# The scratch for the lists of GpSimd's transfers, 16 KB or 32 KB a partition

## The edit

The program is built with a scratch of 32768 bytes a partition for the lists of transfers that GpSimd writes, where the size was not given before (16 KB). To make room, the two buffers `hid_n_sb` of the prologue are now views of `held_sb`.

```diff
-        hid_n_sb = [sb(f"hid_n_sb{i}", [P, GB * NP]) for i in range(2)]
...
         held_sb = [sb(f"held_sb{i}", [P, SC]) for i in range(2)]
+        hid_n_sb = [held_sb[i][:, 0:GB * NP] for i in range(2)]
...
-    nc = _bacc.Bacc("TRN2", target_bir_lowering=False, num_devices=1)
+    nc = _bacc.Bacc("TRN2", target_bir_lowering=False, num_devices=1, dynamic_dma_scratch_size=32768)
```

## The computation

```
def _L0_gnn_ref(x, edge_attr, ...):
    x_t = _mlp2(x, W1n, b1n, W2n, b2n)
    e_t = _mlp2(edge_attr, W1e, b1e, W2e, b2e)
    msgs = x_t[src] * e_t * dp_scale
    aggregated = jax.ops.segment_sum(msgs, dst, num_segments=num_nodes)
    out = x + aggregated * res_w
    ...
    return (out - mu) * jax.lax.rsqrt(var + EPS) * gamma + beta

def _L1_gnn_ref(x, edge_index, W1, b1, W2, b2):
    x_i = x[dst]
    x_j = x[src]
    edge_features = jnp.concatenate([x_i, x_j - x_i], axis=-1)
    h = jax.nn.relu(edge_features @ W1 + b1)
    edge_messages = h @ W2 + b2
    out = jax.ops.segment_max(edge_messages, dst, num_segments=x.shape[0])
    return jnp.where(jnp.isfinite(out), out, jnp.zeros_like(out))

x = x + _L0_gnn_ref(relu(layernorm(x)), ...)
x = x + _L1_gnn_ref(relu(layernorm(x)), ...)
```

## The kernel as it stood

| what | value |
|---|---|
| median of three runs | 8587.62 us |
| the profiled execution, its own time | 8588.22 us |
| its span | 8586.1 us |
| PE busy | 5341.2 us (62%) |
| DVE busy | 3588.2 us (42%) |
| ACT busy | 1768.0 us (21%) |
| POOL busy | 6309.8 us (73%), 6572 instructions |
| the queue of GpSimd's transfers (q0) | 214592 packets, 215.35 MB, 12.3% of 16 engines |
| the chain that ended last | POOL 60%, issue 27%, DMA 5%, PE 5%, DVE 2% |

### One profiled run, no edit

How to read it: one execution, slowest core, us unless ns; L and a number is a source line. 1 busy time by engine, 2 the same in 40 slices (tenths; PEclk the granted TensorE clock), 3 DMA queues, 4 the chain that set the end, 5 groups by cost and what they waited for, 6 DMA issues and landing times.

```text
span 8586.1 us, 80134 instructions
## 1 busy us (share of the span) xinstructions
PE 5341.2 (62%) x15268; PEld 2661.4 (31%) x15268; DVE 3588.2 (42%) x4605; ACT 1768.0 (21%) x2866; POOL 6309.8 (73%) x6572
## 2 busy tenths in 40 slices
PE   6777777777777777777325555555555555555551
PEld 3333333333333333333212222222222222222220
DVE  5544454544444454455623333333333333333333
ACT  2111111111111111111102222222222222222220
POOL 2777777777777777777777777777777777777777
PEclk9999999999999999999855555555555555555555
DMA  2333333333333333333112222222222222222221
GB/s 75 92 90 90 90 91 91 92 90 90 90 90 92 91 92 90 90 90 91 43 42 78 77 80 77 78 77 79 79 77 78 77 79 79 78 77 78 78 79 43
DMA packets 480577, 695.77 MB, mean 81 GB/s; under 512 B 147672, under 2 KB 149364, under 8 KB 480304
## 3 DMA queue, kind: packets, MB, share of 16 engines
q1 hardware_dynamic: 265390, 480.09, 16.5%
q0 software_dynamic: 214592, 215.35, 12.3%
q10 hardware_dynamic: 578, 0.13, 0.0%
HBM read 373.59 MB, written 321.09 MB: 81 GB/s over the span
## 4 chain that ended last, share of the span: by engine, by line
POOL 60%; issue 27%; DMA 5%; PE 5%; DVE 2%; POOLq 1%; ACT 0%; ACTq 0%; DVEq 0%; SPq 0%
POOL got_sb L383 56%; DMA got_sb<-node_table,idx_sb 5%; PE psum L595 3%; POOL agg_sb L396 2%; POOL agg_sb L411 1%; POOL first_rows L404 1%; PE psum L575 0%; POOLq L192 0%; DVE idx_sb L817 0%; PE psum L564 0%; PE psum L591 0%; DMA b2n_row<-in_b2n 0%; DVE msg_sb L838 0%; DVE h_sb L751 0%; DVE sq_sb L753 0%
## 5 line engine op out<-in xcount | busy, mean ns | idle before, releaser
L383 POOL DMA_INDIRECT got_sb<-node_table,idx_sb x6256 | 5921.4, 947 | 2141.8 <-issue 1943.1
L595 PE MATMUL psum<-ident,got_sb 128*128 128x128 f32 x3128 | 870.7, 434 | 2130.6 <-DMA got_sb<-node_table,idx_sb 2130.6
L595 PEld LDWEIGHTS psum<-ident,got_sb 128*128 128x128 f32 x3128 | 559.8, 217 | 2807.7 <-issue 1476.3
L620 PE MATMUL psum<-hid_sb,W2e_sb 128*128 128x512 f32 x782 | 810.6, 1139 | 603.9 <-DVE hid_sb L763 603.9
L951 DVE TENSOR_TENSOR_SCAN held_sb<-psum,held_sb,eT_sb 128x512 f32<-128x512 f32 x390 | 500.1, 1282 | 1039.5 <-ACT eT_sb L523 1039.5
L958 DVE TENSOR_TENSOR hid_sb<-held_sb,psum 128x512 f32<-128x512 f32 x391 | 269.0, 688 | 1357.6 <-PE psum L595 1357.6
L595 PE MATMUL psum<-ident,run_sb 128*128 128x128 f32 x3128 | 829.5, 421 | 2.1 <-DVE run_sb L970 2.1
L616 PE MATMUL psum<-attr_sb,W1e_sb 64*128 64x512 f32 x782 | 809.8, 1137 | 4.9 <-DMA attr_sb<-in_attr_streams 4.9
L718 PE MATMUL psum<-act_sb,W_sb 128*128 128x512 f32 x782 | 748.7, 1061 | 0.1
L468 ACT ACTIVATE rows_sb<-psum 128x512 f32<-128x512 f32 x782 | 459.9, 588 | 1325.3 <-PE psum L595 1325.3
L529 ACT ACTIVATE act_sb<-hid_sb 128x512 f32<-128x512 f32 x391 | 246.0, 629 | 2184.7 <-DVE hid_sb L958 2184.7
(11 more groups left out here) (125 smaller groups left out, 3913.8 us busy)
## 6 DMA issues: line engine op xcount, KB each, us to landing
scan_rows<-rows_sb SPq DMA_DIRECT2D x782, 256.0 KB, 2.3
got_sb<-node_table,idx_sb POOLq DMA_INDIRECT x6256, 2.4
first_rows<-zeros SPq DMA_DIRECT2D x391, 256.0 KB, 2.1
held_in<-first_rows SPq DMA_DIRECT2D x391, 256.0 KB, 2.6
attr_sb<-in_attr_streams SPq DMA_DIRECT2D x391, 128.0 KB, 2.6
seg_sb<-same_row SPq DMA_DIRECT2D x1564, 1.0 KB
node_table<-agg_sb SPq DMA_DIRECT2D x10, 560.0 KB
agg_sb<-scan_rows,last_idx POOLq DMA_INDIRECT x200, 2.8
```

Source lines behind the costliest of these rows:

```text
L383: pool.indirect_dma_start(got_sb[k][:, (2 * j + s) * D:(2 * j + s + 1) * D], None, table, bass.IndirectOffsetOnAxis(ap=idx_sb[k][:, s * J ...
L595: last = pe.transpose(bank[b][:, j * P:(j + 1) * P], rows(j), ident[:, :])
L620: pe.matmul(bank[1][:, :], W2e_sb[:, :], hid_sb[:, :], start=True, stop=True).then_inc(e_mm, 1)
```

## A guess before measuring

GpSimd's issue of the gathers was taken to bound the kernel. Halving the stops to 29 at 2.0 us saves 58 us, with nothing added: 8587.6 - 58 is 8530, taken as 8532 us, range 8515 to 8588 us.

## Timing with the edit

Faster: a run takes 1.2% less time than it did.

The changed kernel takes 8486.85 us (median of four runs, 8485.04 to 8491.73) against 8587.72 us before; the ratio is 0.9883, with a 95% interval of 0.9871 to 0.9895. That is 100.9 us less, where 56 had been forecast. The profiled execution of the changed kernel took 8491.73 us, with a span of 8489.7 us.

The account below looks back on a forecast made before the run.

Parts of the forecast that it names:

- What bounds the kernel: GpSimd's issue of gathers, one every 1.25 us, sets the time; TensorE waits 2130.6 us for the fetched rows.
- the breaks in the rhythm: Among GpSimd's gathers, gaps of 1.96 us instead of 0.30, 112 gathers apart, read as the 16 KB used once through.
- The price of a stop: In GpSimd's gathers, 1.66 us of longer gap plus 0.31 us of slower gather, about 2.0 us each.
- the 58: Stops expected with 16 KB: 6256 gathers and 300 other indirect transfers, one stop every 112, 116 us in all.
- How many stops are left: With 32 KB, one stop every 224 indirect transfers, about 29 at the same price, so 58 us go.
- the period of 112: Gathers counted between two long gaps of GpSimd, at 432.92 and 574.97 us, from 142.05 us at 1.25 us each.
- a stop as long as the scratch is large: GpSimd's stops halve in number but cost twice as much; time stays at 8587 us (within 0.2%: chance 0.17).
- a stop that counts loop turns: GpSimd's stops follow a count of gathers or loop turns, not the scratch; 8587 us (within 0.2%: chance 0.17).

## Afterwards

### Why the prediction was right in its direction and too small

The forecast was 8532 us, and 8486.85 us was measured, under the range. The main cause: with 16 KB the scratch filled one gather behind the end of a tile of eight, time after time, and each time GpSimd stopped; with 32 KB, by the room that a gather takes, it fills three behind, and all 54 stops are gone, which took 102.9 us from the two rows of gathers. The prediction had half of the stops left.

**What bounds the kernel.** It was said that GpSimd's row of gathers sets the time, so that whatever goes from it goes from the end. That held: 102.9 us went from the two rows of gathers, and 96.4 us from the span.

**That the breaks in the rhythm are GpSimd getting room back in its scratch.** This held. With the scratch back at 16384 bytes, the buffers shared as in the changed kernel and a pad in place of the missing 16 KB, the 54 stops and the time of before were back (8581.1 us against 8581.3). In the scatter of the first rows, 100 transfers between the layers, the stops come every 19, 39 and 49 transfers for 8, 16 and 20 KB, and with 32 KB there is one, behind the 78th.

**The price of a stop.** It was put at 2.0 us and 116 us in all. The two rows of gathers lost 102.9 us with their 54 stops, 1.9 us for each, the slow gathers behind them counted in; the 300 other indirect transfers, counted in with the 58, gave nothing: of their two stops one went, and together they took 0.8 us more. This term was nearly right.

**How many stops are left: the step that failed.** The prediction said: "With 32 KB a stop should come every 224 transfers, about 29 times." It took for granted that every time the scratch is used through, GpSimd stops for about 2 us. With 32 KB there was no stop in the gathers at all, and the time fell by 100.9 us instead of 56. What the runs put in its place:

- What decides is where in a tile of eight gathers the scratch fills. 16384 bytes hold 113 gathers, 14 tiles and one more, so GpSimd runs out of room directly behind a tile's first gather. 17536 bytes, room for 121, which is 15 tiles and one, brings the stops back: 8595.9 us, the time of before beside it (8595.6). 16256 bytes, room for 112, exactly 14 tiles, has none: 8497.5 us.
- GpSimd waits for the tile before. Its last gather lands about 2.4 us after its issue, and the stopped gather starts 1.80 us after that landing (1.798 to 1.800 us in all 54 stops of the kernel before). That is about 3.0 us after the first gather of its own tile: 2.94 us with room for 113, 3.10 with room for 121, 2.98 with room for 114 (16512 bytes), where one more gather has been issued meanwhile and the gap is 0.8 us instead of 2.0. With room for 116 (16768 bytes) those 3.0 us are past when the scratch fills, and no stop is seen (8494.0 us). So at 1.25 us a gather, only places one and two behind a tile's end should cost anything; at its end, and three, four and six behind it, no stop was seen, and five and seven were not run. 32 KB, which at 144 bytes a gather is room for 227 = 28 x 8 + 3, is the run with three, and no other run tried that place.
- The bad place repeats. After the first stop the next comes every 112 gathers (every 120 with room for 121), a whole number of tiles. So a size that is hit once is hit in every round, and one that is missed once seems to be missed always: the six sizes without a stop at the start have none in either layer. That is why the count goes from 54 to 0 and not to 27.

The range began at 8515 us and had its weight between half of the stops and all of them left. That the stops might vanish was not weighed at all. The sign was there to read: the period of 112 that the prediction itself found is exactly 14 tiles, so every stop sat at the same place in a tile, and whether that place mattered was not asked. The other ways out that it named, a stop as long as the scratch is large, or a stop that counts loop turns, are both excluded by the runs with 17 and 20 KB, which had no stop in the gathers: 8480.1 and 8483.1 us. A stop does grow with the scratch, but far less than in step: in the scatter from 2.3 us with 8 KB to 2.8 us with 32 KB.

**What stays open.** It isn't shown what happens in the 1.80 us between the landing and the next gather. That time grows with what is listed (below), by which it would be about 3.1 us with the 224 gathers of 28 tiles, an estimate, and the stop with 32 KB would then end about 4.3 us after the tile's first gather, not 3.0. Three gathers behind, at 3.75 us, a short stop should then still be seen, and there is none; so why the third place is free is not fully explained. What marks a tile for GpSimd is shown only in part. At a tile's end the kernel both waits on semaphores and changes the semaphore that the gathers raise. The scatters wait on a semaphore ahead of each transfer and all raise the same one, and they stop each time the scratch is full. The fetches of the last rows have no wait between them, but their semaphore changes every 20; with 16 KB they never stop, and with 8 KB they stop ahead of every 20th. That points to the semaphore that is raised and not to the wait; no run changed it for the gathers. That the scratch does fill in the gathers at the free sizes follows from their room, since a fill that costs nothing leaves no row.

### What to carry to other kernels

Where GpSimd issues many equal indirect transfers, look for a gap that comes back after a fixed number of them. If there is one, the size of the scratch is worth a few runs, and the smallest step may do as much as the largest: here 128 bytes fewer gave the full 1.1% and needed no room, while 1152 bytes more gave nothing. Before counting on "twice the buffer, half the stops", compare the period of the stops with the period of the loop: if one is a whole multiple of the other, they are locked, and every round meets the same place: with 16384 bytes all rounds stopped for about 2 us, with 16512 for 0.8 us, with 16256 not at all. Transfers that all raise one semaphore, as the scatters here, stopped each time the scratch was full at every size that was run.

### What the runs showed of the hardware that was not expected

- The stop is not a shortage of room for work in flight. With some 112 gathers listed, a gather lands 2.4 us after its issue in the median, at one gather each 1.25 us, so about two are under way, by this estimate.
- After the landing that GpSimd waits for, the time to the next transfer grows with the number listed. In the scatters, where the transfer directly before is the one waited for, it is 0.74 to 0.75 us with 19 of them, 0.99 with 39, 1.10 with 49 and 1.44 with 78, and in the gathers 1.80 us with 112 and 1.89 with 120. Either row makes 12 ns for each further transfer.
- Behind each stop of layer 0, the third gather after the stopped one takes about 1.27 us instead of 0.95; 27 of them, in layer 0 alone. They go when the stops go, and they also come with the short stops of 16512 bytes. What slows them is not shown.
- The clock of TensorE granted in layer 0 was 1.00 before and 0.52 in the profiled execution after, the upper (2.4 GHz) and about the lower (1.2 GHz) of its two levels. The two stretches in the view by windows, first of before, then of the changed kernel (busy time and instructions of each engine, then the granted clock, the DMA share, GB/s):

```profile
150.00:4050.00 3900.00, 2916.65 (x8053) 1378.84 (x8054) 1940.44 (x2687) 757.00 (x1152) 2916.28 (x3078) 1.00 0.31 91
```

```profile
150.00:4050.00 3900.00, 2957.10 (x8175) 1397.07 (x8175) 1995.31 (x2725) 767.57 (x1168) 2948.68 (x3123) 0.52 0.34 92
```

It cost next to nothing: of the changed kernel's four runs, the two at a mean granted clock of 0.77 took 8485.0 and 8485.2 us, the two at 0.54 8488.5 and 8491.7. Even at the lower clock more gathers fit into the same stretch (3123 GpSimd instructions against 3078), because the stops are gone: GpSimd sets the pace, and TensorE waits for it at either level.
